# Router chunks in column tiles, tile copies on two engines, a later first weight split

### Which function is being tuned?

```python
def _L0_ffn_ref(x, gate_up_proj, down_proj, router_w):      # B, S, D = x.shape, D = 512
    h = x.reshape(-1, D)
    logits = h @ router_w.T                                  # 8 experts, hidden size 352
    probs = jax.nn.softmax(logits, axis=-1)
    vals, idx = lax.top_k(probs, 2)
    vals = vals / vals.sum(axis=-1, keepdims=True)
    combine = zeros.at[arange(T)[:, None], idx].add(vals)
    # for each expert: gate, up = split(h @ gup.T); y = silu(gate) * up @ dp.T
    #                  acc = acc + combine[:, e] * y

x = x + 0.5 * _L0_ffn_ref(_layernorm(x), gate_up, down, router_w)
x = x + _L0_attn_ref(_layernorm(x), w_qkv, w_out, b_out)     # 16 heads, (2, 1024, 512)
x = x + 0.5 * _L0_ffn_ref(_layernorm(x), gate_up, down, router_w)
```

### Which lines change?

The router's weights are stored so that a load takes 32 columns (8 of them meant, the others of the next chunk or zero), and the product of each chunk goes to its own group of 32 PSUM partitions, through a `tile_position` of its own, with no adding up. VectorE copies all 128 partitions to SBUF. The four partial logits are added where they are transposed back: this is now a product with a constant matrix (`PICK`) that has a one in every 32nd row for each expert. Transposed tiles go round four PSUM banks, and VectorE copies tiles 2 to 6 of the first pass instead of ScalarE. The high part of the first expert's weights is now made by ScalarE after its tile copies, the low part by VectorE after the first row lists. The first quarter of x is loaded ahead of the constants, the router and the key rows. The diff, cut to its core:

```diff
...
-IDENT, IOTA, ROW, TILE_ROW, EDGE, SLOT_ROW, CONSTS = 0, 128, 256, 257, 265, 274, 282
+IDENT, IOTA, ROW, TILE_ROW, SLOT_ROW, PICK, CONSTS = 0, 128, 256, 257, 265, 273, 281
...
+    HT_BY_DVE = ((2, 3, 4, 5, 6), ())
     FIRST_LISTS = (2, 4)
...
         bias = sb(ctx, "bias", [P, D])
-        router = sb(ctx, "router", [P, KC, NE])
+        router = sb(ctx, "router", [P, (KC - 1) * NE + P // KC])
...
-            logitsT = y_sb[0:NE, :, :].rearrange("e n d -> e (n d)")
             logits = sb(moe, "logits", [P, TT, NE])
...
         ROWS_BANK, GATE_BANK, UP_BANK, ACTS_BANK, Y_BANK = 0, 1, 3, 5, 6
-        HT_BANK, LOGITS_BANK, WARM_BANK, PREFIX_BANK, ROUTE_BANK = 1, 3, 4, 5, 6
+        HT_BANKS, LOGITS_BANK, WARM_BANK, PREFIX_BANK, ROUTE_BANK = (1, 2, 0, 4), 3, 4, 5, 6
         VALUE_BANK, SCORE_BANK, OUT_BANK = 5, 1, 5
...
         rows_hi, silu_done, acts_hi, y_copied = sem("rows_hi"), sem("silu_done"), sem("acts_hi"), sem("y_copied")
-        hT_copied = sem("hT_copied")
+        hT_copied, hT_copied_dve, logitsT_copied = sem("hT_copied"), sem("hT_copied_dve"), sem("logitsT_copied")
         unit_hi, query_hi, values_copied = sem("unit_hi"), sem("query_hi"), sem("values_copied")
...
         dve_step, setup_done = sem("dve_step"), sem("setup_done")
-        logitsT_copied = sem("logitsT_copied")
         var_ready, ln_ready, shifted_ready = sem("var_ready"), sem("ln_ready"), sem("shifted_ready")
...
+        def wait_hT(engine, m, t):
+            of_dve = [(i, n) for i in range(2) for n in HT_BY_DVE[i]]
+            of_act = [(i, n) for i in range(2) for n in range(TILES[i]) if (i, n) not in of_dve]
+            if (m, t) in of_dve:
+                engine.wait_ge(hT_copied_dve, of_dve.index((m, t)) + 1)
+            else:
+                engine.wait_ge(hT_copied, of_act.index((m, t)) + 1)
+        def hT_buffer_free(engine, m, t):
+            n = ((0, TT)[m] + t) // PER
+            if n >= 2:
+                engine.wait_ge(routed, n - 1)
+        def hT_tile(m, t):
+            n = (0, TT)[m] + t
+            return hT[:, n // PER % 2, :, n % PER * P:(n % PER + 1) * P]
...
-            sp.dma_start(const[:], consts).then_inc(const_in, 16)
-            sp.dma_start(router[:], w_router).then_inc(const_in, 16)
-            sp.dma_start(key_rows[STACK:MAXIMA, :], key_blocks).then_inc(const_in, 16)
             x_tiles = x.rearrange("(t p) d -> p t d", p=P)
...
                 sp.dma_start(x_sb[:, tiles, :], x_tiles[:, tiles, :]).then_inc(x_in[n], 16)
+                if n == 0:
+                    sp.dma_start(const[:], consts).then_inc(const_in, 16)
+                    sp.dma_start(router[:], w_router).then_inc(const_in, 16)
+                    sp.dma_start(key_rows[STACK:MAXIMA, :], key_blocks).then_inc(const_in, 16)
             load_gu(0)
...
                     gu_buffer_free(act, j)
-                    if j == 1:
-                        act.wait_ge(gu_lo_done, GU_CHUNKS)
                     wait_gu_loaded(act, j)
...
             def hT_of(m, t):
-                n = (0, TT)[m] + t
-                act.wait_ge(hT_full, n + 1)
-                if n >= 2 * PER:
-                    act.wait_ge(routed, n // PER - 1)
-                nc.scalar.activation(hT[:, n // PER % 2, :, n % PER * P:(n % PER + 1) * P],
-                                     ps[:, HT_BANK + t % 2, :].rearrange("p (c q) -> p c q", q=P), ACT.Copy).then_inc(hT_copied, 1)
+                act.wait_ge(hT_full, (0, TT)[m] + t + 1)
+                hT_buffer_free(act, m, t)
+                nc.scalar.activation(hT_tile(m, t), ps[:, HT_BANKS[t % 4], :].rearrange("p (c q) -> p c q", q=P),
+                                     ACT.Copy).then_inc(hT_copied, 1)
...
                     std(slice((n + 1) * PER, (n + 2) * PER))
-                if n:
-                    for t in pairs[n - 1]:
+                for t in pairs[n - 1] if n else []:
+                    if t not in HT_BY_DVE[0]:
                         hT_of(0, t)
...
             for t in pairs[-1]:
-                hT_of(0, t)
+                if t not in HT_BY_DVE[0]:
+                    hT_of(0, t)
+            split_gu(0)
             route(0)
...
-            def hi_first():
-                dve.wait_ge(gu_in[0], 16)
-                size = GU_COLS // GU_CHUNKS
-                for c in range(GU_CHUNKS):
-                    cols = slice(c * size, (c + 1) * size)
-                    v.tensor_copy(gu_hi[:, 0, cols], gu_raw[0][:, cols]).then_inc(gu_hi_done, 1)
+            def logitsT_of(m, n):
+                dve.wait_ge(routed, (0, TT)[m] // PER + n + 1)
+                v.tensor_copy(logitsT[:, n * PER * P:(n + 1) * PER * P], ps[:, ROUTE_BANK + n % 2, 0:PER * P]).then_inc(logitsT_copied, 1)
+            def hT_of(m, t):
+                dve.wait_ge(hT_full, (0, TT)[m] + t + 1)
+                hT_buffer_free(dve, m, t)
+                v.tensor_copy(hT_tile(m, t), ps[:, HT_BANKS[t % 4], :].rearrange("p (c q) -> p c q", q=P)).then_inc(hT_copied_dve, 1)
...
                 ts = slice(0, T)
-                for n in range(T // PER):
-                    dve.wait_ge(routed, (0, TT)[m] // PER + n + 1)
-                    v.tensor_copy(logitsT[:, n * PER * P:(n + 1) * PER * P], ps[0:NE, ROUTE_BANK + n % 2, 0:PER * P]
-                                  ).then_inc(logitsT_copied, 1)
-                    if m == 0 and n in (0, 1):
-                        split_gu(0, (EARLY, LATE)[n])
                 dve.wait_ge(logits_full, m + 1)
...
                 list_rows(m, FIRST_LISTS[m] - 1)
+                if m == 0:
+                    split_gu(0)
...
             rstd(slice(TT - PER, TT))
-            hi_first()
+            for t in HT_BY_DVE[0]:
+                hT_of(0, t)
+                if t >= PER and t % PER == PER - 1:
+                    logitsT_of(0, t // PER - 1)
+            for n in range(TT // PER - 2, TT // PER):
+                logitsT_of(0, n)
             route(0)
...
             rstd(slice(0, QT))
+            logitsT_of(1, 0)
             route(1)
...
+                    for t in range(n * PER, (n + 1) * PER):
+                        wait_hT(pe, m, t)
                     done = (0, TT)[m] // PER + n
-                    pe.wait_ge(hT_copied, (done + 1) * PER)
                     if done >= 2:
...
                     for c in range(KC):
-                        mm = pe.matmul(ps[0:NE, ROUTE_BANK + n % 2, 0:PER * P], router[:, c, :], hT[:, done % 2, c, :],
-                                       start=c == 0, stop=c == KC - 1)
+                        mm = pe.matmul(ps[c * P // KC:(c + 1) * P // KC, ROUTE_BANK + n % 2, 0:PER * P], router[:, c * NE:c * NE + P // KC],
+                                       hT[:, done % 2, c, :], start=True, stop=True, tile_position=(0, c * P // KC))
                     mm.then_inc(routed, 1)
...
                 for t in range(T):
-                    n = (0, TT)[m] + t
                     pe.wait_ge(h_ready, (0, 2 * TT)[m] + t + 1)
-                    if n >= 2:
-                        pe.wait_ge(hT_copied, n - 1)
-                    transpose_h(ps[:, HT_BANK + t % 2, :], h_tile(m, t)).then_inc(hT_full, 1)
+                    if t >= len(HT_BANKS):
+                        wait_hT(pe, m, t - len(HT_BANKS))
+                    elif m:
+                        wait_hT(pe, 0, TT - len(HT_BANKS) + t)
+                    transpose_h(ps[:, HT_BANKS[t % 4], :], h_tile(m, t)).then_inc(hT_full, 1)
                     if t % PER == PER - 1 and t >= PER:
...
                 route(T // PER - 1)
-                pe.wait_ge(logitsT_copied, ((0, TT)[m] + T) // PER)
                 for t in range(T):
-                    mm = pe.transpose(ps[:, LOGITS_BANK, t * NE:(t + 1) * NE], logitsT[:, t * P:(t + 1) * P], ident[0:NE, 0:NE])
+                    pe.wait_ge(logitsT_copied, ((0, TT)[m] + t) // PER + 1)
+                    mm = pe.matmul(ps[:, LOGITS_BANK, t * NE:(t + 1) * NE], logitsT[:, t * P:(t + 1) * P], const[:, PICK:PICK + NE],
+                                   start=True, stop=True)
                 mm.then_inc(logits_full, 1)
...
-def constants_of(np, tiles):
+def constants_of(np, tiles, chunks, experts):
...
     c[:, TILE_ROW:TILE_ROW + tiles] = np.arange(tiles) * P
-    c[:, EDGE:EDGE + tiles + 1] = np.arange(tiles + 1) * P
+    for e in range(experts):
+        c[e::P // chunks, PICK + e] = 1
     c[:, SLOT_ROW:SLOT_ROW + tiles] = np.arange(tiles) * P + np.arange(P)[:, None]
...
```

More of the change, by code:

```diff
@@ L115, in macaron_block @@
     QT = QUERIES // P
-    NE = w_router.shape[2]
+    NE = w_gu.shape[0]
     H = w_gu.shape[2] // (2 * KC)
@@ L286, in macaron_block @@
             y_sb = sb(moe, "y_sb", [P, 3, D])
+            logitsT = y_sb[:].rearrange("p n d -> p (n d)")
             y_short = pair[0:SHORT, 0, :, :]
@@ L1973 @@
     dn = own(dn.reshape(E, HT, P, D).transpose(0, 2, 1, 3)).reshape(E, P, HT * D)
-    router = own(np.asarray(L0_ffn_router_w).T.reshape(KC, P, E).transpose(1, 0, 2))
```

(4 more changed lines are left out.)

### What did one profiled run look like?

How to read it: one execution, slowest core, us unless ns; L and a number is a source line. 1 busy time by engine, 2 the same in 40 slices (tenths; PEclk the granted TensorE clock), 3 DMA queues, 4 the chain that set the end, 5 groups by cost and what they waited for, 6 DMA issues and landing times.

```text
span 502.3 us, 7897 instructions; the slowest of 8 cores (495.3 to 502.3 us)
## 1 busy us (share of the span) xinstructions
PE 405.9 (81%) x2882; PEld 314.6 (63%) x2882; DVE 324.8 (65%) x710; ACT 218.7 (44%) x351; POOL 133.0 (26%) x137
## 2 busy tenths in 40 slices
PE   4744999999988987168699997997877786798984
PEld 4423877977967965156587754655444466787772
DVE  3765756655654632489636159585887836899977
ACT  1721643543543532226211634436248322776750
POOL 0003042242252222114010024233243701544420
PEclk9685999999999999569799999999799979998999
DMA  7982644744655313647435503206500610599732
GB/s 202 297 225 61 217 160 142 247 159 146 238 171 152 135 42 114 208 149 133 98 83 152 117 1 72 55 1 155 213 1 1 219 55 2 189 297 337 248 129 89
DMA packets 21761, 71.72 MB, mean 143 GB/s; under 512 B 4380, under 2 KB 7068, under 8 KB 19152
## 3 DMA queue, kind: packets, MB, share of 16 engines
q1 hardware_dynamic: 17504, 59.42, 38.9%
q0 software_dynamic: 4208, 11.68, 7.4%
HBM read 54.16 MB, written 9.44 MB: 127 GB/s over the span
## 4 chain that ended last, share of the span: by engine, by line
PE 51%; DVE 24%; DMA 9%; ACT 6%; issue 6%; POOL 3%; SPq 0%; POOLq 0%; DVEq 0%; ACTq 0%
PE ps L1556 29%; DMA pair<-y_rows 4%; PE ps L1866 3%; DVE gu_lo L1078 3%; PE ps L1838 3%; PE ps L1692 3%; DMA rows<-h_rows,token_row 2%; PE ps L1585 2%; DVE block_max L1431 2%; PE ps L1644 2%; POOL x_sb L800 2%; PE ps L1567 2%; PE ps L1878 2%; DVE x_sb L1382 2%; DMA x_sb<-x 2%
## 5 line engine op out<-in xcount | busy, mean ns | idle before, releaser
L1078 DVE TENSOR_TENSOR gu_lo<-gu_raw,gu_hi 128x704 fp32r<-128x704 f32 (+1 forms) x69 | 67.1, 1006 | 15.3 <-ACT gu_hi L821 15.1
L696 POOL DMA_INDIRECT rows<-h_rows,token_row x31 | 35.6, 1147 | 83.4 <-DVE result_row L1216 69.5
L706 POOL DMA_INDIRECT y_rows<-y_sb,result_row x22 | 23.5, 1069 | 121.0 <-ACT y_sb L907 97.7
L821 ACT ACTIVATE gu_hi<-gu_raw 128x704 fp32r<-128x704 f32 (+1 forms) x76 | 53.4, 754 | 2.1 <-issue 2.1
L907 ACT ACTIVATE y_sb<-ps 128x512 f32<-128x512 f32 (+1 forms) x32 | 16.6, 517 | 75.4 <-PE ps L1556 61.9
L800 POOL TENSOR_TENSOR x_sb<-x_sb,bias 128x256 f32<-128x256 f32 x28 | 22.5, 802 | 98.8 <-DVE bias L1474 97.9
L1042 ACT ACTIVATE pair<-ps 128x1024 f32<-128x1024 f32 x32 | 32.6, 1024 | 35.7 <-PE ps L1878 35.3
L1431 DVE TENSOR_REDUCE block_max<-ps 128x4 f32<-128x512 f32 x64 | 41.8, 686 | 8.4 <-PE ps L1838 8.1
L1556 PE MATMUL ps<-gu_hi,rowsT_hi 128*128 128x352 f32 x192 | 43.3, 348 | 1.4 <-issue 1.4
L1284 DVE TENSOR_TENSOR rowsT_lo<-ps,rowsT_hi 128x512 fp32r<-128x512 f32 x24 | 16.5, 689 | 36.5 <-ACT rowsT_hi L877 36.5
L1556 PE MATMUL ps<-gu_lo,rowsT_hi 128*128 128x352 f32 x192 | 39.1, 326 | 0.0
(11 more groups left out here) (177 smaller groups left out, 821.3 us busy)
## 6 DMA issues: line engine op xcount, KB each, us to landing
gu_raw<-w_gu SPq DMA_DIRECT2D x16, 1408.0 KB, 8.0
dn_raw<-w_dn SPq DMA_DIRECT2D x16, 768.0 KB, 7.1
pair<-y_rows SPq DMA_DIRECT2D x10, 512.0 KB, 4.5
gu_raw<-w_attn SPq DMA_DIRECT2D x4, 1024.0 KB, 5.7
kst<-kT_hi SPq DMA_DIRECT2D x24, 128.0 KB, 2.4
x_sb<-x SPq DMA_DIRECT2D x4, 512.0 KB, 8.2
h_rows<-h_sb SPq DMA_DIRECT2D x6, 256.0 KB, 7.2
kst<-kT_lo SPq DMA_DIRECT2D x12, 128.0 KB, 2.4
```

The costliest lines, as they stand in the source:

```text
L696: nc.gpsimd.indirect_dma_start(out=rows[0:rows_of_block, slot, :], out_offset=None, in_=h_rows, in_offset=bass.IndirectOffsetOnAxis(ap=tok ...
L821: nc.scalar.activation(gu_hi[:, j % 2, cols], gu_raw[place][:, cols], ACT.Copy).then_inc(gu_hi_done, 1)
L1078: v.tensor_tensor(gu_lo[:, j % 2, cols], gu_raw[raw_place(j)[0]][:, cols], gu_hi[:, j % 2, cols].bitcast(F32), ALU.subtract).then_inc(gu_l ...
```

### How long did it take before?

| | before |
|---|---|
| median of 3 runs | 503.82 us |
| the profiled execution's own time | 504.13 us |
| its span, slowest core | 502.3 us |
| TensorE busy | 405.9 us (81%) |
| VectorE busy | 324.8 us (65%) |
| ScalarE busy | 218.7 us (44%) |
| GpSimd busy | 133.0 us (26%) |
| mean granted TensorE clock, slowest core | 0.923 of full speed |
| DMA | 71.72 MB, mean 143 GB/s |

### What did the forecast say?

The prediction took the first pass's serial chain from the load of x to the logits as the bound, with VectorE becoming a co-limit. It summed 503.8 - 6.2 (first dispatch) - 1.0 (second pass) = 496.6 us, range 493.0 to 501.0.

### Did it help?

Faster: a run takes 1.1% less time than it did.

The changed kernel took 498.80 us (median of 5 runs) against 503.82 us. The ratio is 0.9885 with a 95% interval of 0.9859 to 0.9911: about 5.8 us less.

The account below looks back on a forecast made before the run.

Parts of the forecast that it names:

- The end of the first dispatch: First expert pass, load of x to logits: router products of 8.8 us become 2.5 to 3.5; logits near 25 us, 6.3 earlier.
- The cold stretch stays: First dispatch: granted clock stays 0.51 up to 22.6 us, where a tile pair took 1.97 us to transpose against 1.03 later.
- loading x first: Start of the first pass: x loaded ahead of the constants gives about 1 us.
- VectorE as the next limit: First dispatch: VectorE becomes a co-limit, with five tile copies near 0.6 us and four logits copies near 0.4 us.
- The summing products: Second pass: larger weight loads in the summing products cost 0.2 us; no such cost was named for the first pass.
- The deferred split: After the first lists: costs VectorE about 3.3 us, mostly in the wait for the gather; about 0.1 us is lost.
- The second pass: Its one exposed router product falls from 1.89 us to about 0.6, less 0.2 for weight loads: 1.0 us gained.
- The rival: TensorE stays longer at half clock, late split holds up first blocks; ends at 505 us. No own chance; slower 0.05.

### Why was the prediction right in its time, and wrong in three of its steps?

The forecast was 496.6 us, with a range of 493.0 to 501.0; the kernel took 498.80 us. The main cause of the measured gain of 5.8 us is the router's column groups: the products of the four chunks of a tile pair side by side, each in its own 32 PSUM partitions, instead of one after the other. Put alone into the kernel before, they made it 4.2 us faster (ratio 0.9917, interval 0.9889 to 0.9946); with them alone taken out of the changed kernel, 3.7 us of its 5.8 were lost, give or take 2 us. A pair of tiles takes 0.64 us on TensorE instead of 1.89 at full clock, and 1.08 instead of some 3.5 at half. The Trainium skill, TensorEngine Tiling, section Theoretical Speedup, gives a speed-up of up to 4 times where a small dimension is 32 or less. By that the pair would take 0.47 us, an estimate from the page's figure; the trace has 1.89 / 0.64 = 2.95 times, which is within that bound.

- **The end of the first dispatch: right in size.** The forecast had the logits near 25 us, 6.3 us earlier. They came at 25.15 us in the profiled core, and in the median core at 24.9 instead of 30.6 us, 5.7 us earlier. That the size fits is in part luck: the clock rose where the forecast held it at half, and the way back from the logits' transposed form, which it left out, took 1.3 us more.
- **"The cold stretch stays": wrong, and with it the 1 us for loading x first.** The forecast took the half clock up to 22.6 us as given, and gave x loaded first 1 us without naming a mechanism. It is not that the data came earlier: VectorE's statistics of the second pair of tiles began at 10.37 us before and 10.28 us after, and the dispatch runs on from there. What moved is the warm-up, a row of products on the constants that TensorE runs ahead of its first real work. It ran from 3.96 to 9.6 us before, and TensorE then idled for 4.26 us; it ran from 6.94 to 12.4 us after, and idled for 1.43 us before the first transposes. The granted clock in the 9.6 us that follow was 0.51 (profiled core before) and 1.00 (after). With x loaded first and nothing else changed in the kernel before, the logits came 2.8 us earlier; with the constants put first again in the changed kernel, 1.4 us later. In the first of these runs the five cores granted 1.00 took 15.4 to 15.8 us from their first normalization to the logits, and the one that stayed at 0.64 took 17.7 us, as did cores at 0.64 in the kernel before (17.5 to 17.8 us). So the clock made the difference; that the warm-up's place made the clock is the reading that fits all these cores, but no run moved the warm-up without the loads. The Trainium skill, TensorE: Matmul & The Clock Gate, section What's actually happening, says that a hardware block sets the clock by how busy the engine has recently been; the two placements of one warm-up, with 4.26 and 1.43 us of idle time behind them, agree with that.
- **The two gains overlap.** Each shortens the same TensorE stretch. Alone in the kernel before, the column groups brought the logits 3.5 us and the load order 2.8 us forward, 6.3 us in all; the changed kernel with all tile copies on ScalarE, which has both, had them 5.0 us earlier. With the column groups in, TensorE is no longer the whole chain of the profiled core, and the whole time could not resolve the load order (ratio 0.9872 without it, give or take 0.006, and 0.9885 with it).
- **VectorE as the next limit: right.** In the profiled core's chain after, its variances and copies run up to the last product. With all tile copies on ScalarE instead the logits came only 0.7 us later, so sharing the copies bought little.
- **The summing products, left out of the first pass: wrong.** The forecast had larger weight loads for them in the second pass alone, at 0.2 us. In the first pass they are the last 1.93 us of the chain, where the small transposes took 0.67 us: eight tiles now need 16 weight loads, busy for 1.89 us, where there had been eight loads in 0.57 us.
- **The deferred split "about 0.1 us": wrong by a factor of ten.** This is the subtraction that makes the low part of the first expert's weights. The forecast put its 3.3 us into VectorE's wait for the gather. It missed that the first short block's copy, which VectorE makes after the split, also frees the PSUM bank for the next transposes: in the profiled core TensorE waited 2.60 us for it, where it had waited 1.43 us for the second gather before. And the gathers themselves slowed, from 0.96 to 0.99 us to as much as 1.67 us beside the split. In four cores the copy came last, in the other four the slowed second gather. From the logits to the first block's down product the median core took 24.5 us before, 25.5 us after, and 24.8 us with the column groups but no deferred split. Some 0.7 to 1.0 us was given back here. With half the split moved ahead of the last list the copy came 0.95 us earlier, but the product after it only 0.33 us, since the slowed gather now ended last in every core.
- **The second pass: right.** 1.0 us was forecast; its dispatch fell from 5.64 to 4.79 us, 0.85 us. With the chunks' products one after the other in the changed kernel it took 5.68 us in seven of eight cores, so all of it is the column groups.

The sum: 5.7 us at the first logits, less 1.0, and 0.85 in the second pass make 5.5 us, beside 5.8 us by the ratio. The forecast of 7.2 us in all was too high by 0.6 us at the logits, 0.9 us of the split and 0.15 us in the second pass. The rival, a longer stretch at half clock and a late split that eat the gain and end at 505 us, came in its second half alone: the clock of the dispatch rose, and the split gave back 1.0 us of 5.7.

It stays open why the 1.4 us that the changed kernel loses at the logits with the constants loaded first shrink to 0.4 us at the first block. In the median core the down product comes 25.2 us after the logits against 25.5, which is 0.3 us of that 1.0; neither that nor the rest was taken apart.

### What carries over to other kernels?

Where several chunks are multiplied into the same 8 output partitions one after the other, giving each chunk its own column group and summing later paid 4 us here, even with a summing step of 1.9 us. Look at where a warm-up ends against where the real work begins: with the warm-up 3 us later, the granted clock of the next 10 us was 0.82 or more in seven of eight cores, where it had been 0.64 or less in all eight. Work put into an engine's idle time is free only if nothing behind it in that engine's order frees a buffer, and if it doesn't slow the transfer that is being waited for.

### What did the runs show of the hardware?

- The second and third of GpSimd's indirect gathers took 0.95 to 0.99 us when VectorE did not split weights, and 1.27 to 1.69 us, in all runs and cores, when they began while its subtraction of two SBUF operands ran (1.39 us in the profiled core after). Those that began before the subtraction took no longer than alone, 0.96 us where it ran beside 0.91 us of one. The Trainium skill, GPSIMD Engine Reference, section 8. Key points, says that GpSimd shares its SBUF interfaces with VectorE and that the two contend in instructions with two SBUF inputs; the trace agrees, with 0.3 to 0.7 us more for each gather that began after the subtraction.
- The first pair of transposes, 1.97 us at half clock after 4.26 us of idle time, took 1.36 us in the profiled core after, where TensorE had been idle for 1.43 us ahead of them, with the wait for the second normalized tile in it.
- A tile pair's router products in four column groups (256 moving columns) took 1.08 us at half clock and 0.64 us at full clock: 1.7 times as long, and not twice.
